# Second attention on one core: weighted sums issued for two steps at once, with 15 exponential and 4 sum buffers

## What was changed

The blocks of four products are issued in every second step (where the step index within the chunk is odd), for two steps at once, eight products on end. The semaphore of the block (`o_mm`) counts pairs. The exponentials get 15 buffers for 12 and the sums 4 for 2, so that a pair can be kept until its block. The copy of the finished sums (`sums_copy`) moves from score tile 4 to score tile 6 of the next chunk.

```diff
--- before.py
+++ after.py
@@ -64,7 +64,8 @@
 STEPS = JT // GROUP
 NK = NCH * B * STEPS
 SUM_DVE = 5
-EX = 12
+EX = 15
+ES = 4
 O_LAG = 2
 UNITS = 15
 
@@ -72,7 +73,7 @@
 UNITS_AT, UNITS_AHEAD = [2, 2, 3, 3, 2, 3], 5
 PARTS_AT, ROW_AT = 4, 5
 
-COPY_AT, TOQ_AT, BACK_AT = 1, 3, 4
+COPY_AT, TOQ_AT, BACK_AT = 6, 3, 4
 MAXU = [(0, 512), (512, 512), (1024, 512), (1536, 512), (2048, 256)]
 
 
@@ -188,7 +189,7 @@
         assert o <= o_u + 4 * 7 * N
         o = o_p
         ex = put("ex", [P, EX, CH], F32, o); o += 4 * EX * CH
-        es = put("es", [P, 2, CH], F32, o); o += 8 * CH
+        es = put("es", [P, ES, CH], F32, o); o += 4 * ES * CH
         fin = put("fin", [P, CH], F32, o); o += 4 * CH
         onorm = put("onorm", [P, IT, C], F32, o); o += 4 * IT * C
         res = put("res", [B * C, 2, CH], F32, o); o += 8 * CH
@@ -414,10 +415,10 @@
                 if sum_on_dve(step):
                     continue
                 k = GROUP * step
-                if step >= 2:
-                    pool.wait_ge(S["o_mm"], step - 1)
+                if step >= ES:
+                    pool.wait_ge(S["o_mm"], (step - ES) // 2 + 1)
                 pool.wait_ge(S["s_exp"], k + 2)
-                v = es[:, step % 2]
+                v = es[:, step % ES]
                 own(nc.gpsimd.tensor_tensor(v, ex[:, k % EX], ex[:, (k + 1) % EX], ALU.add))
                 own.wait()
                 pool.wait_ge(S["s_exp"], k + 3)
@@ -694,21 +695,22 @@
             def weighted_sums(k):
 
                 n, s = divmod(k, STEPS)
-                pe.wait_ge(S["s_exp"], GROUP * (k + 1))
-                on_dve = sum(sum_on_dve(i) for i in range(k + 1))
-                if sum_on_dve(k):
+                pe.wait_ge(S["s_exp"], GROUP * (k + 2))
+                on_dve = sum(sum_on_dve(i) for i in range(k + 2))
+                if on_dve:
                     pe.wait_ge(S["ex_sum_dve"], on_dve)
-                else:
-                    pe.wait_ge(S["ex_sum"], k + 1 - on_dve)
+                pe.wait_ge(S["ex_sum"], k + 2 - on_dve)
                 if k == 0:
                     pe.wait_ge(S["v_copied"], 3)
                 if s == 0 and n:
                     pe.wait_ge(S["o_copied"], n)
-                for f in range(GROUP):
-                    mm(ps[32 * f:32 * f + 32, 7, 0:CH], vst[n // NCH][:, GROUP * s + f], ex[:, (GROUP * k + f) % EX],
-                       start=(s == 0), stop=(s == STEPS - 1))
-                mm(ps[96:128, 7, 0:CH], wt("ones")[:, 0:C], es[:, k % 2], start=(s == 0),
-                   stop=(s == STEPS - 1)).then_inc(S["o_mm"], 1)
+                for h in range(2):
+                    for f in range(GROUP):
+                        mm(ps[32 * f:32 * f + 32, 7, 0:CH], vst[n // NCH][:, GROUP * (s + h) + f],
+                           ex[:, (GROUP * (k + h) + f) % EX], start=(s + h == 0), stop=(s + h == STEPS - 1))
+                    last = mm(ps[96:128, 7, 0:CH], wt("ones")[:, 0:C], es[:, (k + h) % ES], start=(s + h == 0),
+                              stop=(s + h == STEPS - 1))
+                last.then_inc(S["o_mm"], 1)
 
             for n in range(-1, NCH * B + 1):
                 for s in range(STEPS):
@@ -728,8 +730,9 @@
                     if n < 0:
                         for m in second_projections(s - 1) if s else []:
                             subtract_high(m)
-                    if 0 <= STEPS * n + s - O_LAG < NK:
-                        weighted_sums(STEPS * n + s - O_LAG)
+                    k = STEPS * n + s - O_LAG
+                    if k % 2 and 0 < k < NK:
+                        weighted_sums(k - 1)
                     for unit in units[2:]:
                         max_scores(*unit)
                     if n < 0 and s == 0:
@@ -758,7 +761,7 @@
 
             def sums_copy(n):
 
-                act.wait_ge(S["o_mm"], STEPS * (n + 1))
+                act.wait_ge(S["o_mm"], STEPS // 2 * (n + 1))
                 if n:
                     act.wait_ge(S["ot_mm"], n)
                 nc.scalar.copy(fin[:], ps[:, 7, 0:CH]).then_inc(S["o_copied"], 1)
@@ -927,9 +930,9 @@
                     k = JT * n + j
                     act.wait_ge(S["s_mm"], k + 1)
                     if k >= EX:
-                        act.wait_ge(S["o_mm"], (k - EX) // GROUP + 1)
+                        act.wait_ge(S["o_mm"], (k - EX) // (2 * GROUP) + 1)
                     A(ex[:, k % EX], ps[:, 3 + k % 4, 0:CH], ACT.Exp).then_inc(S["s_exp"], 1)
-                    if j == GROUP * COPY_AT + 1 and n:
+                    if j == COPY_AT and n:
                         sums_copy(n - 1)
                     if j == GROUP * ROW_AT and n + 1 < NCH * B:
                         max_store(n + 1)
@@ -1185,9 +1188,9 @@
             def add_exponentials(k):
 
                 dve.wait_ge(S["s_exp"], GROUP * (k + 1))
-                if k >= 2:
-                    dve.wait_ge(S["o_mm"], k - 1)
-                v, e0, e1_, e2_ = es[:, k % 2], *(ex[:, (GROUP * k + f) % EX] for f in range(GROUP))
+                if k >= ES:
+                    dve.wait_ge(S["o_mm"], (k - ES) // 2 + 1)
+                v, e0, e1_, e2_ = es[:, k % ES], *(ex[:, (GROUP * k + f) % EX] for f in range(GROUP))
                 add_up(v, e0, e1_)
                 V.tensor_tensor(v, v, e2_, ALU.add).then_inc(S["ex_sum_dve"], 1)
```

## The computation

```python
def _L1_conv_ref(x, Wq, bq, Wk, bk, Wv, bv):
    ...
    q = _conv1x1(x, Wq, bq).reshape(b, c, n)
    k = _conv1x1(x, Wk, bk).reshape(b, c, n)
    v = _conv1x1(x, Wv, bv).reshape(b, c, n)
    scores = jnp.einsum('bci,bcj->bij', q, k)
    attn = jax.nn.softmax(scores, axis=-1)
    out = jnp.einsum('bcj,bij->bci', v, attn)
    return out.reshape(b, c, h, w)
...
x = x + _L0_conv_ref(_gn(x), ...)
x = x + _L1_conv_ref(_gn(x), ...)
```

## Where the time went without the edit

| | |
|---|---|
| time, median of 3 (range) | 449.86 us (448.09 to 452.7) |
| profiled execution: time / span | 447.87 us / 445.7 us |
| mean granted TensorE clock | 0.964 |
| busy share of the span: TensorE, VectorE, ScalarE, GpSimd | 85%, 80%, 60%, 61% |
| the same from 345 to 360 us (in the second attention), of 15 us | 14.32, 12.78, 8.74, 10.52 us |

### Its profile

How to read it: one execution, slowest core, us unless ns; L and a number is a source line. 1 busy time by engine, 2 the same in 40 slices (tenths; PEclk the granted TensorE clock), 3 DMA queues, 4 the chain that set the end, 5 groups by cost and what they waited for, 6 DMA issues and landing times.

```text
span 445.7 us, 7202 instructions
## 1 busy us (share of the span) xinstructions
PE 378.2 (85%) x2467; PEld 269.5 (60%) x2467; DVE 358.8 (80%) x555; ACT 265.7 (60%) x601; POOL 271.4 (61%) x240
## 2 busy tenths in 40 slices
PE   1898997687887898856679989999999999999996
PEld 0686787687886778855446655455545555465442
DVE  5876439999999999999858567888888888988833
ACT  2365374478777778775427385655466556655672
POOL 4729414768778687787340008666866686668661
PEclk9898998599999999999999599999999999999999
DMA  4000710711000000100000000000000000000000
GB/s 132 0 1 0 98 56 0 102 51 39 9 25 25 23 27 0 48 1 2 0 0 1 0 0 1 3 4 7 0 7 4 6 1 6 7 4 1 6 5 10
DMA packets 3155, 7.94 MB, mean 18 GB/s; under 512 B 752, under 2 KB 1136, under 8 KB 2960
## 3 DMA queue, kind: packets, MB, share of 16 engines
q1 hardware_dynamic: 3120, 7.49, 7.7%
HBM read 1.47 MB, written 0.59 MB: 5 GB/s over the span
## 4 chain that ended last, share of the span: by engine, by line
PE 48%; DVE 29%; issue 11%; ACT 6%; SPq 2%; DMA 2%; POOL 1%; DVEq 0%; ACTq 0%; POOLq 0%
PE ps L708 10%; PE ps L651 10%; DVE yb L1079 7%; PE ps L691 6%; DVE small L1085 4%; PE ps L440 3%; DVE yb L1112 3%; DVE es L1192 3%; PE ps L576 3%; DVE small L1171 3%; PE ps L551 3%; PE ps L461 2%; PE ps L612 2%; PE ps L678 2%; PE ps L669 2%
## 5 line engine op out<-in xcount | busy, mean ns | idle before, releaser
L1171 DVE TENSOR_REDUCE small<-ps 128x1 f32<-128x512 f32 (+1 forms) x180 | 109.6, 633 | 31.1 <-PE ps L651 30.4
L931 ACT ACTIVATE ex<-ps 128x384 f32<-128x384 f32 x216 | 91.4, 494 | 56.6 <-PE ps L691 56.3
L421 POOL TENSOR_TENSOR es<-ex 128x384 f32<-128x384 f32 x58 | 60.3, 1040 | 78.5 <-PE ps L710 44.5
L651 PE MATMUL ps<-kst,qst 96*128 96x512 f32 (+1 forms) x180 | 74.5, 438 | 1.6 <-DVE small L1171 1.3
L402 POOL TENSOR_TENSOR rsum<-rsum,prob 128x576 f32<-128x576 f32 x36 | 56.0, 1556 | 25.2 <-DVE rsum L1125 23.7
L576 PE MATMUL ps<-yb,gt 120*128 120x120 f32 (+2 forms) x360 | 50.7, 289 | 20.6 <-DVE yb L1112 20.0
L708 PE MATMUL ps<-ex,vst 128*32 128x384 f32 x432 | 60.9, 497 | 7.8 <-DVE es L1192 7.4
L576 PEld LDWEIGHTS ps<-yb,gt 120*128 120x128 f32 x360 | 44.2, 194 | 31.3 <-DVE yb L1112 25.1
L424 POOL TENSOR_TENSOR es<-es,ex 128x384 f32<-128x384 f32 x58 | 60.3, 1039 | 4.5
L710 PE MATMUL ps<-es,wts 128*32 128x384 f32 x144 | 60.0, 498 | 0.0
L651 PEld LDWEIGHTS ps<-kst,qst 96*128 96x128 f32 x180 | 33.1, 193 | 43.8 <-DVE small L1171 29.7
(11 more groups left out here) (147 smaller groups left out, 634.3 us busy)
## 6 DMA issues: line engine op xcount, KB each, us to landing
prob<-prob SPq DMA_DIRECT2D x12, 252.0 KB, 2.8
mrest<-mst SPq DMA_DIRECT2D x6, 144.0 KB, 5.8
wts<-in_w SPq DMA_DIRECT2D x1, 857.5 KB, 6.6
mst<-mst SPq DMA_DIRECT2D x4, 192.0 KB, 4.6
x<-in_x SPq DMA_DIRECT2D x2, 288.0 KB, 4.2
out<-res SPq DMA_DIRECT2D x12, 48.0 KB, 1.5
wh<-wl SPq DMA_DIRECT2D x4, 108.0 KB, 3.9
wrst<-wl SPq DMA_DIRECT2D x6, 36.0 KB, 2.1
```

The costliest lines, as they stand in the source:

```text
L421: own(nc.gpsimd.tensor_tensor(v, ex[:, k % EX], ex[:, (k + 1) % EX], ALU.add))
L651: mm(ps[:, k % 2, 0:MAXU[u][1]], qst[b][0:96, q0:q0 + P], kst[b][0:96, MAXU[u][0]:MAXU[u][0] + MAXU[u][1]], start=True, stop=True).then_in ...
L931: A(ex[:, k % EX], ps[:, 3 + k % 4, 0:CH], ACT.Exp).then_inc(S["s_exp"], 1)
L1171: V.reduce_max(mx[:, n % 2, t, u:u + 1], ps[:, k % 2, 0:MAXU[u][1]], AX.X).then_inc(S["a_max"], 1)
```

## Measured

The kernel now needs 5.8% more time.

The changed kernel takes 475.57 us (474.19 to 476.79) where the kernel before takes 448.98 us: a ratio of 1.058, 95% interval 1.054 to 1.063, 26.6 us slower. The forecast, 462 us with a range to 469, had the direction and about half of the size.

The account below looks back on a forecast made before the run. TensorE and VectorE bound the kernel together, each waiting for the other. A chunk of 14.76 us grows to about 16, 1.2 more in some 11 chunks: 13 us, of which 12 taken, giving 462 us, range 450 to 469.

Parts of the forecast that it names:

- TensorE saves the mode changes: TensorE around blocks: pairs save three changes of product mode per chunk, one is spent again, about 0.35 us per chunk.
- VectorE would idle 0.7 to 1.1 us at each of three double blocks: VectorE's reductions: a double block holds TensorE about 1.45 us, two units in hand last 1.3 us; single blocks cost 0.52 or less.
- the larger buffers relax waits that end nowhere last: Larger buffers for GpSimd and ScalarE: the waits they relax end nowhere last, so no time was put on them.
- TensorE keeps its clock: TensorE's durations, never put down as a step: all were taken from rows at granted clock 1.00, with no size given.

## Afterwards

### Why the forecast had the direction and only half of the size

**The main cause.** Three costs of similar size add up, and none of them is work added to TensorE. The change fits 15 exponential and 4 sum buffers in place of 12 and 2 and issues the blocks of four 32-column products in pairs, as double blocks of eight. Between the first and the tenth of the chunks' last blocks (nine distances) the traces have 154.77 us where they had 133.12, 21.65 more:

- *The sums collide (9 x 0.64 = 5.8 us).* With four sum buffers GpSimd no longer waits for TensorE to free one (44.5 us of such waits before, none listed now), and its sum of the next chunk's first step runs beside VectorE's sum of step 5. VectorE's two additions take 1.23 us each where the first took 0.55. With the larger buffers alone and a block in every step, the kernel took 457.12 us beside 450.64, and a chunk 15.40 us for 14.76.
- *Pairs (9 x 0.83 = 7.5 us).* An odd step has two blocks and an even step none. VectorE idles behind each pair, and TensorE's products for the row maxima wait for a bank that VectorE has read (13 waits of the matmuls, 6.2 us, where it was 2 waits and 0.5 us). With pairs and without, the chunk takes 16.23 and 15.40 us with the collision, 15.28 and 14.45 us with one wait more, which holds GpSimd's sum until VectorE's is done. That the blocks' buffers are released later and the sums copied later belongs to this step and was not measured apart; no wait of GpSimd or ScalarE on a block is listed in the changed kernel's trace.
- *The clock (6 x 1.45 = 8.7 us).* Both make VectorE's sum late, and TensorE stands idle 1.88 us for it, 0.66 before. At six of ten such waits the granted clock fell from 2.4 to 1.2 GHz, and the chunk behind took 17.68 us for 16.23. With matmuls put into the wait, the clock stayed up and the kernel took 466.51 us for 475.57.

The three make 22.0 us, against 21.65 seen. Taken from the nine distances of the runs themselves, the steps are 5.50 us (the larger buffers alone, 138.62 us), 7.68 us (pairs, with matmuls in the wait to keep the clock up, 146.30 us) and 8.47 us (the changed kernel, 154.77 us).

The two traced executions, of 476.79 and 447.87 us, lie 28.9 us apart, somewhat more than the medians. The 7.3 us beside the nine distances were not traced to a cause. Of them 2.2 us lie ahead of the second attention's first score, which the change does not touch, 1.6 us behind the tenth of the last blocks, and 3.4 us in the first chunk, where the granted clock was 0.78 from 262 to 285 us and 1.00 before. The first of the waits described here comes after that stretch, so it did not lower the clock there; the runs with GpSimd held and with matmuls in the wait had 0.85 and 0.84 in it too.

**That TensorE saves the mode changes** was right: a double block takes 1.43 us, two single ones 1.58. It was also right that this would not pay: the chunk became longer all the same.

**That VectorE would idle 0.7 to 1.1 us at each of three double blocks** was right. In one chunk of the changed kernel:
```profile
349.20 0.42 DVE L1174 TENSOR_REDUCE small<-ps 128x1 f32<-128x256 f32 x1 [1.05 <-PE ps L652]
...
354.79 1.71 DVE L1174 TENSOR_REDUCE small<-ps 128x1 f32<-128x256 f32 x3 [1.05 <-PE ps L652]
...
360.86 0.42 DVE L1174 TENSOR_REDUCE small<-ps 128x1 f32<-128x256 f32 x1 [0.75 <-PE ps L652]
```
Its price was forecast at 1.2 us a chunk and is 0.83. The reason given, that a double block holds TensorE for 1.45 us on end, was too narrow: with a row-maximum product put between the two halves the wait only moved, and the chunk stayed at 16.27 us.

**That the larger buffers relax waits that end nowhere last** was the first step that failed. GpSimd's wait for a sum buffer was indeed on no path to the end. But it kept GpSimd out of VectorE's way for one of two additions, and those do lie on that path, since TensorE waits for them. The forecast put the buffers at nothing; they cost 0.64 us a chunk. It counted what the wait cost and not what it ordered. The page "SBUF — State Buffer" of the Trainium skill, section "Who interferes with whom", says that a VectorE instruction with two inputs in SBUF contends with a GpSimd instruction that reads SBUF, and that the port pair the two share is an exclusive lock. The traces agree: VectorE's additions take 0.55 us alone and 1.23 beside GpSimd's, where each ends 0.42 us after the addition of GpSimd that started ahead of it (357.64 after 357.22 us, 358.91 after 358.49), and 0.55 and 0.56 again once GpSimd is held.

**That TensorE keeps its clock** was the second step that failed, and it was not even put down as one: every duration was taken from rows at a granted clock of 1.00. The forecast distance of "about 16 us" met the 16.23 us of the chunks at full clock, partly by luck, as it put on the pairs what the collision cost; six chunks then ran 1.45 us over it. The forecast had the wait for the sum as a time on the path, but not as idle time of TensorE. The page "TensorE: Matmul & The Clock Gate" of the Trainium skill, section "What's actually happening", says that a gate passes all pulses of the clock or half of them, by how busy the array has recently been. The traces agree: the passes of a double block start 0.32 us apart behind a wait of one kind and mostly 0.64 us behind the other, and with the wait filled by matmuls they stay at 0.32.

### What to carry to other kernels

Before a buffer is added, look at what the wait that it takes away keeps apart: an engine set free off the path may start beside an instruction that is on it and slow it, as GpSimd slowed VectorE's addition here from 0.55 to 1.23 us. Work given to one engine in larger pieces can starve a partner that has only two results in hand, even where the total falls. And where a change lengthens a wait of TensorE, check the granted clock of the stretch behind it, as the fallen clock cost 1.45 us here, nearly as much as the wait of 1.88 us.

### What the runs showed of the hardware that was not expected

At the same wait of 1.88 us the clock fell six times and stayed up four times, in the order slow, slow, fast, slow, fast, and these five once more; one trace does not show whether that is a rule. Behind the waits of 0.66 us before, of 1.06 us with a row-maximum product between the halves and of 1.31 us with the larger buffers alone, the granted clock stayed at 1.00.

The collision also hits tiny instructions. VectorE's cast of three values per partition took 0.64 us in the mean before, beside GpSimd's sums, and 0.17 us in the changed kernel, where it falls between them (columns: line, engine, operation, count, busy us, mean ns, idle us before):
```profile
L1180 DVE CAST small<-small 128x3 fp32r<-128x3 f32 x12 | 7.7, 643 | 0.4
```
```profile
L1183 DVE CAST small<-small 128x3 fp32r<-128x3 f32 x12 | 2.0, 169 | 0.4
```
So VectorE's busy time is about 0.5 us a chunk lower here, by chance of when the two engines meet; how much of that the chunk gained, no run shows. With a block in every step and GpSimd held it was the copy of three values that met GpSimd, and it took 0.97 to 1.00 us for 0.17.
